# GpSimd's order in the mixture-of-experts stage: the gathers for expert e+3 issued ahead of the scatters of expert e

## The chip, the cores and the metric

One core of a Trainium2 chip (trn2). The metric is the device time of one execution in microseconds (us), as the median of several runs. All arithmetic is float32 at the interface; the products run on pairs of float32r values (a high and a low part).

## What is computed

A vision tower of three parts on 64 images: patches with layer norms and a linear map (64 x 37 = 2,368 tokens of width 192), attention with relative positions, and a feed-forward part with 8 experts, of which each token takes 2. The change lies in the last part. Of its reference, cut:

```python
logits = xf @ Wg                                   # xf: 2368 x 192
topv, topi = jax.lax.top_k(logits, 2)
w = jax.nn.softmax(topv, axis=-1)
order = jnp.argsort(-w[:, 0])                      # tokens by priority
...                                                # slot: expert and place, up to cap = 740 per expert
buf = jnp.zeros((E * cap + 1, C)).at[slot].set(xf[tok_rep])
h = gelu(einsum('ecd,edh->ech', buf_e, W1) + b1)   # 192 -> 768
out = einsum('ech,ehd->ecd', h, W2) + b2           # 768 -> 192
y = zeros((T, C)).at[tok_rep].add(out_flat[slot] * (w_ord * keep)[:, None])
h = h + y
```

## The kernel before

The kernel is written engine by engine, each with its own list of instructions and semaphores between them; no scheduler moves anything. Up to some 427 us it makes the tokens, the attention and the routing. What routing leaves is `gid`, the token number of every slot (8 experts x 6 tiles of up to 128 slots, 740 in all for each expert), and `routed_rows` in DRAM, a row of 196 words for each token: its 192 values and its routing weights. The sums that become the output are in DRAM too, in `running_sums` (`sums`), which starts with the rows after attention.

The expert stage then runs through experts e = 0 to 7, with two buffers (e % 2) for the rows `xe`, for the routing weights `wsel` and for the results `ye`:

- **GpSimd** (queue of its own for indirect DMAs) issues `gather(e)` (L1704 to L1715): six DMAs, one a tile, that fetch the rows of expert e from `routed_rows` to `xe`. It issues `scatter(e)` (L1717 to L1740): six DMAs that add `ye` to `running_sums`. For the last expert it first gathers the sums of its tokens to `acc` (L1726), and the scatter then stores finished rows to `out` (L1735).
- **TensorE**, pass e: `hidden(e)` (L947, 60 products of 370 columns), `expert_rows(e+1)` (L926, the transposes of the next expert's rows, from `xe`, which count `s_xep` up), `results(e)` (L970 and L972, for six tiles).
- **ScalarE**: GELU into `hf` and `hTh` (L1135, L1138), the weighted output bias `b2w` (L1144), the high parts of weights and rows (L1113, L1124, L1118).
- **VectorE**, pass e: `hidden_low` (L1549 for the low part of W2, then L1554 and L1555 for `hTh` and `hTl`), `rows_low` (L1531, L1533), `results` (L1572 and L1579 write `ye` and count `s_ye` up tile by tile; L1525 and L1526 for the low part of W1 stand between them), and then `routing(e+1)` (L1539 to L1544), which makes `wsel` for the next expert from its rows in `xe` and counts `s_wsel` up.
- **SP** loads the weights of the next expert when the low parts of the present ones are made, and behind the scatters of expert 6 copies all of `running_sums` to `out` (L616).

The waits that matter for the order on GpSimd: `gather(e)` for e >= 2 waits until `s_xep` and `s_wsel` have reached e-1 (L1708, L1709), that is until the transposes and the routing of expert e-2 have read the same half of `xe`. `scatter(e)` waits, once, until all 6e scatters before have landed (`s_ys`, L1722), since two experts can add to one row, and then tile by tile for `ye` (`s_ye`, L1732). VectorE's `results(e)` waits until the scatters of e-2 have landed (L1563), since they read the same half of `ye`. In front of the loop at L1751 stand `gather(0)`, the clearing of `acc`, `gather(1)` and `gather(2)`.

Of the kernel before, what the change touches and what calls it, by code (L numbers as in the profile page):

```python
# [92 lines left out]
def tile_rows(i):  # L93
    return min(128, CAP - 128 * i)


def build(nc, x, ln1_g, ln1_b, W_lin, b_lin, ln2_g, ln2_b, pos_embedding, cls_token,
# [7 lines left out]
    with ExitStack() as ctx:  # L105
# [1496 lines left out]
        def _(pool):  # L1602
# [101 lines left out]
            def gather(e):  # L1704

                p = e % 2
                if e >= 2:
                    pool.wait_ge(s_xep, e - 1)  # L1708
                    pool.wait_ge(s_wsel, e - 1)  # L1709
                for n in range(NT):  # L1710
                    r = tile_rows(n)
                    p_.indirect_dma_start(xe[0:r, p, n, :], None, xr_dram,  # L1712
                                          bass.IndirectOffsetOnAxis(ap=gid[0:r, e, n:n + 1], axis=0),
                                          bounds_check=B * T - 1, oob_is_err=False
                                          ).then_inc(s_ex[p] if e else s_one[n], 16)  # L1715

            def scatter(e):  # L1717

                if e == 0:
                    pool.wait_ge(s_h2, 80)  # L1720
                else:
                    pool.wait_ge(s_ys, 16 * NT * e)  # L1722
                if e == E - 1:
                    for n in range(NT):
                        r = tile_rows(n)
                        p_.indirect_dma_start(acc[0:r, n, :], None, sums,  # L1726
                                              bass.IndirectOffsetOnAxis(ap=gid[0:r, e, n:n + 1], axis=0),
                                              bounds_check=B * T - 1, oob_is_err=False).then_inc(s_one[n], 16)
                    pool.wait_ge(s_out, 16)
                for n in range(NT):  # L1730
                    r = tile_rows(n)
                    pool.wait_ge(s_ye, e * NT + n + 1)  # L1732
                    at = bass.IndirectOffsetOnAxis(ap=gid[0:r, e, n:n + 1], axis=0)
                    if e == E - 1:
                        p_.indirect_dma_start(out, at, ye[0:r, e % 2, n, :], None, bounds_check=B * T - 1,  # L1735
                                              oob_is_err=False).then_inc(s_ys, 16)
                    else:
                        p_.indirect_dma_start(sums, at, ye[0:r, e % 2, n, :], None,  # L1738
                                              bounds_check=B * T + NT * 128 - 1, oob_is_err=True,
                                              compute_op=ALU.add).then_inc(s_ys, 16)  # L1740
# [8 lines left out]
            gather(2)  # L1749
            pool.wait_ge(s_acc0, 1)  # L1750
            for e in range(E):  # L1751
                scatter(e)
                if e + 3 < E:
                    gather(e + 3)


# [57 lines left out]
```

## Time and profile before

| | us |
|---|---|
| median of 3 runs | 634.29 (633.77 to 634.34) |
| the profiled execution | 634.66 |
| its span in the trace | 632.9 |
| TensorE products busy | 525.9 (83%) |
| VectorE busy | 437.8 (69%) |
| ScalarE busy | 257.9 (41%) |
| GpSimd busy | 217.3 (34%) |
| all 42 scatters with add, L1738 | 74.7, 1.78 each |
| all 48 gathers, L1712 | 52.3, 1.09 each |

Times are counted from the start of the span. A DMA on GpSimd counts as busy for the time of its issue, not of its transfer. PE is TensorE, DVE VectorE, ACT ScalarE and POOL GpSimd. The idle time in brackets is that of the engine just before, with what ended it. The expert stage covers the last 205 us. Where the text says "period", it is the time between the same instruction of two experts.

### The profile page before, as it was taken

To read this page: it belongs to the slowest core of one execution; us is meant where nothing else is said; L and a number is where in the kernel's file an instruction comes from. 1 tells how busy PE (TensorE), PEld (TensorE's weight loads), DVE (VectorE), ACT (ScalarE), POOL (GpSimd) and SP (SyncE) were. 2 spreads that over 40 slices of the span, in tenths; PEclk is the share of its full clock that TensorE was granted. 3 is DMA by queue.
4 is the path that set the end of the run, shared out by engine and by line. 5 is a ranking of instruction groups with operands and counts; after the bars stand their busy time and mean duration, and the time that the engine had idled before them with its cause. 6 is when DMAs were issued, how large, how long until landed. Compare 5 with 4: busy or idle time off the path is not lost.

```text
span 632.9 us, 12213 instructions
## 1 busy us (share of the span) xinstructions
PE 525.9 (83%) x4206; PEld 497.9 (79%) x4206; DVE 437.8 (69%) x1028; ACT 257.9 (41%) x410; POOL 217.3 (34%) x204
## 2 busy tenths in 40 slices
PE   5989338999999999999999743353999999999983
PEld 4979338989989989989999632222999999999982
DVE  6829754777786776776776656593578778777853
ACT  1322404442542542442443114400855865685560
POOL 0147611112012012022021020017577788787364
PEclk9998759999999999999999585555899999999997
DMA  9799572201201202102102046203364565376251
GB/s 200 162 230 240 160 138 51 50 19 33 49 10 39 49 4 46 43 6 49 35 15 49 2 114 170 77 1 101 108 146 115 123 154 123 84 166 150 21 164 33
DMA packets 61498, 55.85 MB, mean 88 GB/s; under 512 B 28693, under 2 KB 52053, under 8 KB 60671
## 3 DMA queue, kind: packets, MB, share of 16 engines
q1 hardware_dynamic: 52319, 46.92, 29.8%
q0 software_dynamic: 9152, 8.59, 8.1%
q8 instruction: 14, 0.23, 0.2%
q14 instruction: 13, 0.11, 0.1%
HBM read 40.21 MB, written 18.27 MB: 92 GB/s over the span
## 4 chain that ended last, share of the span: by engine, by line
PE 46%; DVE 14%; ACT 13%; issue 9%; SPq 5%; DMA 5%; POOL 4%; DVEq 2%; POOLq 1%; ACTq 0%
PE PS L972 7%; PE PS L715 6%; PE PS L738 6%; PE PS L694 5%; ACT wide L1009 4%; PE PS L970 4%; ACT hTh L1138 3%; PE PS L947 2%; DMA wide<-x 2%; PE PS L731 2%; DVE hTl L1555 2%; PE PS L729 2%; PE PS L730 2%; PE PS L722 2%; SPq L469 2%
## 5 line engine op out<-in xcount | busy, mean ns | idle before, releaser
L1606 POOL TENSOR_TENSOR rs<-ve,nhalf 111x1 f32<-111x1 f32 (+2 forms) x37 | 24.6, 664 | 268.0 <-DVE ve L1286 195.4
L1738 POOL DMA_INDIRECT running_sums<-ye,gid x42 | 74.7, 1780 | 36.2 <-DVE ye L1579 27.1
L972 PE MATMUL PS<-w2hl,hTh 128*128 128x384 f32 (+1 forms) x288 | 82.8, 357 | 0.0
L970 PE MATMUL PS<-w2hl,hTl 128*128 128x192 f32 (+1 forms) x288 | 73.6, 256 | 3.9 <-DVE hTl L1555 3.9
L947 PE MATMUL PS<-xeT,w1h 128*128 128x370 f32 x288 | 65.9, 338 | 2.9 <-issue 2.9
L1555 DVE TENSOR_TENSOR hTl<-hf,hTh 128x740 fp32r<-128x740 f32 x48 | 44.6, 928 | 26.3 <-ACT hTh L1138 25.1
L1712 POOL DMA_INDIRECT xe<-routed_rows,gid x48 | 52.3, 1089 | 26.7 <-issue 13.9
L970 PEld LDWEIGHTS PS<-w2hl,hTl 128*128 128x128 f32 (+1 forms) x288 | 53.8, 187 | 6.4 <-issue 5.5
L947 PEld LDWEIGHTS PS<-xeT,w1h 128*128 128x128 f32 x288 | 52.1, 194 | 3.1 <-issue 3.1
L972 PEld LDWEIGHTS PS<-w2hl,hTh 128*128 128x128 f32 (+1 forms) x288 | 53.1, 184 | 0.5
L694 PE MATMUL PS<-xT,wh 128*128 128x222 f32 x264 | 47.3, 290 | 5.5 <-DVE xT L1300 5.5
L947 PE MATMUL PS<-xeT,w1l 128*128 128x370 f32 x192 | 49.0, 337 | 0.0
L1135 ACT ACTIVATE hf<-PS,b1s 128x740 f32<-128x740 f32 x48 | 42.0, 876 | 6.3 <-PE PS L947 3.9
L694 PEld LDWEIGHTS PS<-xT,wh 128*128 128x128 f32 x264 | 38.2, 200 | 7.9 <-issue 7.8
L715 PE MATMUL PS<-wide 111*111 111x96 f32 x352 | 39.7, 276 | 0.0
L653 PE MATMUL PS<-narrow 128*128 128x192 f32 x216 | 38.8, 331 | 0.0
L715 PEld LDWEIGHTS PS<-wide 111*111 111x111 f32 x352 | 38.0, 190 | 0.7
L1317 DVE SCALAR_TENSOR_TENSOR wide<-PS,ind,wide 111x296 f32<-111x296 f32 x66 | 34.6, 524 | 5.2 <-issue 2.0
L653 PEld LDWEIGHTS PS<-narrow 128*128 128x128 f32 x216 | 35.5, 194 | 0.5 <-issue 0.5
L729 PE MATMUL PS<-woh,oTh 128*111 128x192 f32 x132 | 34.2, 259 | 0.9 <-DVE oTl L1347 0.9
L947 PEld LDWEIGHTS PS<-xeT,w1l 128*128 128x128 f32 x192 | 35.0, 193 | 0.0
L694 PE MATMUL PS<-xT,wl 128*128 128x222 f32 x176 | 34.9, 281 | 0.0
(218 smaller groups left out, 1236.0 us busy)
## 6 DMA issues: line engine op xcount, KB each, us to landing
wide<-x SPq DMA_DIRECT2D x12, 576.0 KB, 13.8
w1r<-L_ffn_W SPq DMA_DIRECT2D x16, 384.0 KB, 4.9
rel_scores<-wide SPq DMA_DIRECT2D x66, 73.0 KB
w2r<-L_ffn_W SPq DMA_DIRECT2D x8, 576.0 KB, 4.4
w1r<-L_ffn_W SPq DMA_DIRECT2D x16, 192.0 KB, 4.6
wide<-rel_scores SPq DMA_DIRECT2D x22, 111.0 KB, 2.2
out<-running_sums SPq DMA_DIRECT2D x1, 1776.0 KB, 7.6
narrow<-L_tok_pos_embedding SPq DMA_DIRECT2D x6, 288.0 KB
```

Of the source, the lines that this page charges most:

```text
L653: last = pe.matmul(PS[:, 4 + u % 4, 0:D], xTt[:, u % 2, c, :], W_cen[:, c, :], start=(c == 0), stop=(c == PC - 1))
L694: last = pe.matmul(PS[:, bank, (m % 2) * G2:(m % 2 + 1) * G2], lhsT, xT[:, b_, :], start=(nth == 0 and m % 2 == 0), stop=(nth == len(BLOCK ...
L715: last = pe.matmul(heads(4 - 2 * g, V)[:, j, :], pT[:, g, j * G:(j + 1) * G], v_sb[:, g, h * V:(h + 1) * V], start=(j % HB == 0), stop=Tru ...
L729: pe.matmul(PS[0:G, g, 0:D], oTh[:, g, at], woh[:, c, :], start=(c == 0), stop=False)
L738: last = pe.matmul(PS[0:G, 2 * g + n, 0:HB * V], xT[:, b_, g * G:(g + 1) * G], (wh, wl)[w][:, b_, at:at + HB * V], start=(nth == 0), stop= ...
L947: last = pe.matmul(PS[:, hidden_bank(c) + n, 0:HALF], (w1h, w1l)[hl][:, b_, w], xeT[:, b_, n * HALF:(n + 1) * HALF], start=(nth == 0), sto ...
L970: pe.matmul(PS[0:n, bank, 0:D], hTl[:, c, at], w2hl[:, c, 0, :], start=(c == 0), stop=False, skip_group_check=True)
L972: last = pe.matmul(PS[0:n, bank, 0:2 * D], hTh[:, c, at], both(w2hl[:, c, :, :]), start=False, stop=(c == HC - 1), skip_group_check=True)
L1135: last = nc.scalar.activation(hf[:, c % 2, :].rearrange("p (a n) -> p a n", a=2), src, ACT.Gelu, bias=b1s[:, p, c:c + 1])
L1555: v.tensor_tensor(hTl[:, c, :], hf[:, c % 2, :], hTh[:, c, :].bitcast(F32), ALU.subtract).then_inc(s_hl, 1)
L1712: p_.indirect_dma_start(xe[0:r, p, n, :], None, xr_dram, bass.IndirectOffsetOnAxis(ap=gid[0:r, e, n:n + 1], axis=0), bounds_check=B * T - ...
L1738: p_.indirect_dma_start(sums, at, ye[0:r, e % 2, n, :], None, bounds_check=B * T + NT * 128 - 1, oob_is_err=True, compute_op=ALU.add).then ...
```

## The change

In the loop over experts GpSimd issues `gather(e+3)` first and `scatter(e)` second; before it was the other way round. For e = 5, 6 and 7 there is no expert e+3, and the loop is as it was. No instruction, wait or buffer is added or taken away.

```diff
             pool.wait_ge(s_acc0, 1)
             for e in range(E):
-                scatter(e)
                 if e + 3 < E:
                     gather(e + 3)
+                scatter(e)
```

The list of GpSimd at the loop's start, before. L1712 are gathers, five tiles of 128 rows and one of 100; L1738 are scatters; `routing_weights_ready` is `s_wsel`, `xeT_psum` is `s_xep`, `y_scaled` is `s_ye` and `y_scattered` is `s_ys`.

```order
L1738 DMA running_sums<-ye,gid 3136x192 [waits y_scaled,rows_with_attention_stored,sums_cleared]
L1738 DMA running_sums<-ye,gid 3136x192 [waits y_scaled] x5
L1712 DMA xe<-routed_rows,gid 128x196 [waits routing_weights_ready,xeT_psum]
L1712 DMA xe<-routed_rows,gid 128x196 x4
L1712 DMA xe<-routed_rows,gid 100x196
L1738 DMA running_sums<-ye,gid 3136x192 [waits y_scaled,y_scattered]
```

The same place in the change:

```order
L1712 DMA xe<-routed_rows,gid 128x196 [waits routing_weights_ready,xeT_psum,sums_cleared]
L1712 DMA xe<-routed_rows,gid 128x196 x4
L1712 DMA xe<-routed_rows,gid 100x196
L1738 DMA running_sums<-ye,gid 3136x192 [waits y_scaled,rows_with_attention_stored]
L1738 DMA running_sums<-ye,gid 3136x192 [waits y_scaled] x5
L1712 DMA xe<-routed_rows,gid 128x196 [waits routing_weights_ready,xeT_psum]
```

The six gathers of expert 3, with their wait for the routing of expert 1, have come in front of the scatters of expert 0, and so on for each expert up to 4.

The end of GpSimd's list, as the difference. The first two rows are the scatters of expert 5, those with a + belong to expert 6 by their place, and L1726 is the gather of `acc`:

```order
 L1738 DMA running_sums<-ye,gid 3136x192 [waits y_scaled,y_scattered]
 L1738 DMA running_sums<-ye,gid 3136x192 [waits y_scaled] x5
+L1738 DMA running_sums<-ye,gid 3136x192 [waits y_scaled,y_scattered]
+L1738 DMA running_sums<-ye,gid 3136x192 [waits y_scaled] x5
 L1726 DMA acc<-running_sums,gid 128x192 [waits y_scattered]
 L1726 DMA acc<-running_sums,gid 128x192 x4
```

Before, the gathers of expert 7 stood between the scatters of experts 4 and 5; now the scatters of 4, 5 and 6 follow one another with nothing between. The lists of the other engines are the same in both.

## Rows read from the trace of the kernel before

**Rows 1.** Windows: stretch, length, busy us of each engine, clock, DMA share, GB/s.

```profile
461.40:483.60 22.20, 21.89 (x145) 21.52 (x145) 16.95 (x32) 14.55 (x20) 17.03 (x12) 1.00 0.60 136
...
594.60:609.20 14.60, 14.60 (x95) 14.54 (x94) 11.07 (x23) 8.65 (x14) 9.91 (x7) 1.00 0.36 39
```

**Rows 2.** Waits, 455 to 633 us: total us, times, longest.

```profile
POOL running_sums L1738 <- DVE ye L1579: 27.1, 12, 9.8
...
PE PS L970 <- DVE hTl L1555: 3.9, 8, 1.6
```

**Rows 3.** Timeline of VectorE, the last wsel in two passes: start, us, instruction.

```profile
468.43 0.17 DVE L1544 TENSOR_TENSOR wsel<-wsel,valid 128x6 f32<-128x6 f32 x1
...
557.84 0.17 DVE L1544 TENSOR_TENSOR wsel<-wsel,valid 128x6 f32<-128x6 f32 x1 [0.17 <-issue]
```

**Rows 4.** Timeline of GpSimd, first and last issues of groups.

```profile
474.10 1.11 POOL L1712 DMA_INDIRECT xe<-routed_rows,gid  x1 [0.30 <-issue]
...
480.76 1.05 POOL L1712 DMA_INDIRECT xe<-routed_rows,gid  x1 [0.30 <-issue]
...
505.82 1.83 POOL L1738 DMA_INDIRECT running_sums<-ye,gid  x1 [1.82 <-DVE ye L1579]
...
516.59 2.03 POOL L1738 DMA_INDIRECT running_sums<-ye,gid  x1 [0.31 <-issue]
...
550.28 1.82 POOL L1738 DMA_INDIRECT running_sums<-ye,gid  x1 [1.83 <-DVE ye L1579]
...
559.86 2.14 POOL L1738 DMA_INDIRECT running_sums<-ye,gid  x1 [0.30 <-issue]
562.31 1.10 POOL L1712 DMA_INDIRECT xe<-routed_rows,gid  x1 [0.30 <-issue]
...
569.46 1.05 POOL L1712 DMA_INDIRECT xe<-routed_rows,gid  x1 [0.30 <-issue]
572.50 1.83 POOL L1738 DMA_INDIRECT running_sums<-ye,gid  x1 [1.99 <-DVE ye L1579]
...
582.84 2.04 POOL L1738 DMA_INDIRECT running_sums<-ye,gid  x1 [0.31 <-issue]
594.69 1.81 POOL L1738 DMA_INDIRECT running_sums<-ye,gid  x1 [9.81 <-DVE ye L1579]
...
604.29 1.82 POOL L1738 DMA_INDIRECT running_sums<-ye,gid  x1 [0.30 <-issue]
609.18 1.75 POOL L1726 DMA_INDIRECT acc<-running_sums,gid  x1 [3.08 <-DMA running_sums<-ye,gid]
```

**Rows 5.** The chain that ended last, 566 to 633 us: start, us, what.

```profile
604.29 4.08 DMA running_sums<-ye,gid
...
608.41 0.54 issue
...
609.18 7.04 DMA acc<-running_sums,gid
```

**Rows 6.** Timeline of both engines, VectorE L1549 and the GpSimd issue next to it.

```profile
442.30 1.35 DVE L1549 TENSOR_TENSOR w2hl<-w2r,w2hl 128x1152 fp32r<-128x1152 f32 x1
...
442.52 2.01 POOL L1712 DMA_INDIRECT xe<-routed_rows,gid  x1 [0.30 <-DVE wsel L1544]
...
468.65 1.36 DVE L1549 TENSOR_TENSOR w2hl<-w2r,w2hl 128x1152 fp32r<-128x1152 f32 x1
...
469.12 2.32 POOL L1738 DMA_INDIRECT running_sums<-ye,gid  x1 [0.30 <-issue]
...
602.42 1.56 POOL L1738 DMA_INDIRECT running_sums<-ye,gid  x1 [0.30 <-issue]
...
602.44 1.37 DVE L1549 TENSOR_TENSOR w2hl<-w2r,w2hl 128x1152 fp32r<-128x1152 f32 x1
```

**Rows 7.** Windows of 2 us near the end, columns as in Rows 1.

```profile
620.00:622.00 2.00, 2.00 (x15) 1.75 (x14) 1.78 (x6) 0.00 (x0) 1.42 (x2) 1.00 0.14 49
...
624.00:626.00 2.00, 0.00 (x0) 0.00 (x0) 0.00 (x0) 0.00 (x0) 1.39 (x3) 0.54 0.16 53
```

## The prediction

> **What bounds the kernel now.** I read the page first, then the busy time by stretch, the waits of GpSimd, its timeline beside VectorE's, and last the chain of waits. TensorE is busy for 83% of the span, and in the expert stage the whole time: a pass over one expert lasts 22.2 us (572.50 less 550.28, the first scatters of 5 and of 4, rows 4), and 21.9 of them are TensorE [rows 1]. GpSimd gathers and scatters under this cover. Its only long waits are for `ye`, 27.1 us in all [rows 2], so as long as its list of a pass fits into 22.2 us it costs nothing. What is not covered is the end: in the last stretches the chain goes from the scatters of expert 6 (six issues), over their landing, to the gather of `acc` and the stores [rows 5]. Whatever moves the last scatter of expert 6, which starts at 604.29 [rows 4], moves the end by as much.
>
> **What the change moves.** Nothing is added or taken away: 30 gathers (experts 3 to 7) go ahead of 30 scatters (experts 0 to 4). The point is what the gather waits for. gather(e+3) wants `s_wsel` at e+2, and that is counted up by routing(e+1), which VectorE runs behind all of results(e). Before, this was no wait, since the scatters of e ended long after it: wsel ends at 468.60 in the pass of expert 0 [rows 3], and gather(3) begins at 474.10 [rows 4]. Now GpSimd can't begin the scatters of e when the first `ye` is there (550.28 for expert 4, some 8 us before wsel ends at 558.01, rows 3 and 4), but idles for wsel, issues six gathers and then scatters. Behind the wait stand the six scatters of e, and behind these (through `s_ys`) those of e+1, and results(e+2) on VectorE.
>
> **Experts 0 to 3: nothing.** By the times worked out below for expert 4, less four periods, the scatters of expert 0 start near 479 and land near 493. results(2) waits for them and begins a few us ahead of 505.82, where its first scatter starts [rows 4], so some 9 us of cover are left. If that cover were gone, each us more would stop VectorE and then TensorE. The gathers come 4 to 5 us earlier than before and are wanted by TensorE more than a pass later. The loads on SP wait for VectorE and ScalarE only; they meet other scatters than before, with several us of room before their use. GpSimd's list of a pass, from the first issue of a scatter to the end of the gathers, is 20.2 us (550.28 to 569.46 plus 1.05, rows 4), so the new order too comes round in 22.2 us: price 0, up to 0.5 us if a pass overruns.
>
> **Experts 4 to 6: the bill.** Up to now the scatters of 4, 5 and 6 began with their `ye`, at 550.28, 572.50 and 594.69 [rows 4]. Now:
> - *Wsel.* routing(5) ends at 558.01 [rows 3]; it lost some 0.5 us to gaps there, so 557.5 to 558.0.
> - *Gather(7).* From the first to the end of the last such issue take 7.7 us (474.10 to 481.81) or 8.2 us (562.31 to 570.51) [rows 4]. Between a signal and the first issue lie 0.8 us (from the landing at 604.29 + 4.08 = 608.37 to 609.18, rows 5). So undisturbed the scatters of 4 begin at 557.5 + 0.8 + 7.7 + 0.3 = 566.3.
> - *Disturbance.* The w2hl subtraction L1549 starts 0.05 us behind wsel (468.60 and 468.65, rows 3 and 6) and takes 1.36. An issue of GpSimd that starts while it runs ends late by what is left of it: 2.01 us for a gather that takes 1.0 otherwise, 2.32 for a scatter that takes 1.56; an issue that started 0.02 us ahead of it lost nothing [rows 6]. Gather(7) now starts in just this place: its first issue can't do its work before 557.5 + 0.05 + 1.36 = 558.9 and ends near 560.0, and five more at 1.3 give 566.5, with the subtractions of `hTl` (0.93 us each, six in a pass) in the way of one or two of them. I take 567.8 for the first scatter of 4; bounds 566.3 and 569.0.
> - *Scatters of 4.* From first to last issue: 10.34 us for expert 5 (and within 0.02 us of it for 0, 1 and 3), 9.58 and 9.60 for experts 4 and 6 which met fewer subtractions, 10.77 for expert 2 [rows 4]. Taken: 10.3, so the last starts at 578.1.
> - *The new wait.* scatter(5) waits until all of 4 has landed. Before, six gathers and idle time lay between two groups and this wait never showed; now nothing lies between them, as there is no gather(8). The price is in the chain: 4.08 us from the start of a group's last scatter to its landing, 0.8 more to the next issue [rows 5]. Scatters of 5: 578.1 + 4.9 = 583.0, long after `ye` of 5, which let them start at 572.50 before. Their last starts at 593.3.
> - *Scatters of 6.* 593.3 + 4.9 = 598.2 in place of 594.69: the wait for landing has taken the place of the wait for `ye`. Last one: 598.2 + 10.3 = 608.5 in place of 604.29, so **4.2 us late**. Here 0.7 is more of disturbance than now (10.3 for 9.6), 3.5 is the late start.
> - *The tail* moves with it. The gather of `acc` lands 7.04 us behind its issue [rows 5] beside the 1,776 KB copy that the same signal releases, as now. Its first issue takes 1.75 us for 1.0 [rows 4]; the 0.75, which I put down to a subtraction L1555, may fall away, which helps only if the copy isn't what holds it: 0 to -0.7. TensorE works until just after 622 before [rows 7], the last 3.6 us on the fifth and sixth tile of expert 7 (half a pass for six tiles is 1.8 us each). These wait for `ye` of earlier tiles, which now comes 4.2 us later, so TensorE idles ahead of them. From 624 to 626, some 2 us after its last product, the granted clock is 0.54, after 1.00 while it worked [rows 7]: for most of that stretch the lower level, 1.2 for 2.4 GHz. The two tiles could so take twice as long, most of it under GpSimd's stores at 1.3 us: 0 to +1. Together +0.3.
>
> Sum: **+4.5 us**. The profiled execution took 634.66 us (span 632.9), so 639.2; against the median of 634.29, which is 0.4 below it, 638.8. With every lower bound the last scatter starts at 566.3 + 9.6 + 4.9 + 9.6 + 4.9 + 9.6 = 604.9, or +0.6; with every upper one at 569.0 + 10.8 + 4.9 + 10.8 + 4.9 + 10.8 = 611.2, or +6.9, and the tail puts up to 1 on top.
>
> **The Trainium skill against the trace.** The rows show plain two-input subtractions holding GpSimd's issues up [rows 6]. The Trainium skill (SBUF — State Buffer, Who interferes with whom) agrees that a VectorE instruction with two SBUF inputs contends with a GpSimd one that reads SBUF and that the first to issue wins; but it infers of the writing of descriptors that tensor_tensor does not stall it and that copies and casts do. By that inference the 2.32 us scatter would not be there, only casts could hold an issue up, and the sum would be +0.6 to +2. The row decides for me that subtractions do; rival A is what is left if something else, tied to the old places, makes the long issues.
>
> **The rivals.**
> - *A, no collisions in the new places.* For it: the scatters of 4 and 6 now run nearly free of them. Against: the long issues fall on running subtractions in every pass. The chain alone is left: +0.6 for the start, up to +2 with one or two collisions. Chance 0.12, half of it within 1.3 us.
> - *B, cover hides it.* The landing is shorter than 4.08 behind the first groups, or the gathers start earlier than I read the wait; the scatters of 6 then again begin with `ye`, at 594.69: 0. Each late us must be taken off twice 4.1 + 0.8 and the disturbances, 3.5 in all. Chance 0.04. That the order changes but the waits make it the old one is ruled out: GpSimd's list in the change has the gathers in front.
> - *C, faster.* VectorE's subtractions of `hTl` release TensorE's second products (3.9 us of idle time over eight experts, rows 2). If scatter issues, at 1.56 us, hold VectorE there more than gathers, at 1.0, the new places free it: up to 0.3 us a pass for six passes, -1.8, and with the least bill of +0.6 it is 633.1. It decides from 0.1 us a pass on, if the bill is the least one. Against: the pass of expert 4, where wsel and w2hl are visibly late, still takes 22.2 us. Chance 0.04.
> - *D, a pass overruns.* GpSimd needs more than 22.2 us for gathers, scatters and the wait behind L1549, and each pass starts later: 0.5 us over four passes, +2 on the forecast, 641.2. Chance 0.12.
>
> **How the numbers follow.** The forecast (+2 to +6.5) has 0.68. The range goes from 635.2 (+0.9, most of A) to 641.2 (+6.9, the upper bounds and much of D); B, C and the rest of D are outside. A measurement of this kernel can tell about 0.2%, 1.3 us, from no change: faster is C with 0.03; same is B, half of A and a rest of C, 0.10; slower 0.87.
>
> **What would show it.** In the profile after: GpSimd idle before the first gather of each pass, ended by wsel on VectorE, for some 27 us in place of the waits for `ye`; the first gather some 1.6 to 2 us long; scatters of 4 from near 568, of 5 from near 583 and of 6 from near 598, the last two after a wait for the landing of `running_sums`; passes of 22.2 us as before; `acc` issued near 613.6. The forecast is wrong if the scatters of 6 start at 594.7, or if the passes themselves grow.

## The result, and the profile after

| | before | after |
|---|---|---|
| median of 15 runs, us | 634.29 (632.11 to 638.54) | 639.94 (637.16 to 644.04) |
| the profiled execution: span | 632.9 | 638.5 |
| expert stage: first issue of gather(0) to the end of the span | 205.3 | 209.9 |

The ratio of the times is 1.0092, with a 95% interval of 1.0066 to 1.0118: the change makes the kernel 0.66 to 1.18% slower, 4.2 to 7.5 us; the medians are 5.65 apart. Forecast were 638.8 and +4.5 us, with a range from 635.2 to 641.2.

The unchanged part ahead of the expert stage took from 425.4 to 428.6 us over the traces of this study. A difference of spans therefore holds up to 3 us that no edit has made. The stage itself is not quite fixed either: two traces of the changed kernel differ in it by 0.8 us (e8). Below, traces are compared by the length of the expert stage, and a place in it is given as its distance from the first issue of gather(0) (427.60 before, 428.58 after): "at 140.5 in the stage".

GpSimd's timeline of the changed kernel; start, length, instruction, in brackets the idle time before and what ended it:

```profile
470.45 1.46 POOL L1712 DMA_INDIRECT xe<-routed_rows,gid  x1 [15.62 <-DVE wsel L1544]
...
477.75 1.05 POOL L1712 DMA_INDIRECT xe<-routed_rows,gid  x1 [0.30 <-issue]
479.11 1.63 POOL L1738 DMA_INDIRECT running_sums<-ye,gid  x1 [0.30 <-issue]
...
559.55 1.78 POOL L1712 DMA_INDIRECT xe<-routed_rows,gid  x1 [2.67 <-DVE wsel L1544]
...
567.74 1.05 POOL L1712 DMA_INDIRECT xe<-routed_rows,gid  x1 [0.30 <-issue]
569.10 1.76 POOL L1738 DMA_INDIRECT running_sums<-ye,gid  x1 [0.30 <-issue]
...
579.34 1.59 POOL L1738 DMA_INDIRECT running_sums<-ye,gid  x1 [0.30 <-issue]
583.91 1.58 POOL L1738 DMA_INDIRECT running_sums<-ye,gid  x1 [2.98 <-DMA running_sums<-ye,gid]
...
593.63 1.59 POOL L1738 DMA_INDIRECT running_sums<-ye,gid  x1 [0.30 <-issue]
598.22 1.59 POOL L1738 DMA_INDIRECT running_sums<-ye,gid  x1 [3.00 <-DMA running_sums<-ye,gid]
...
608.54 1.59 POOL L1738 DMA_INDIRECT running_sums<-ye,gid  x1 [0.31 <-issue]
613.10 1.67 POOL L1726 DMA_INDIRECT acc<-running_sums,gid  x1 [2.97 <-DMA running_sums<-ye,gid]
...
624.45 1.03 POOL L1735 DMA_INDIRECT out<-ye,gid  x1 [3.07 <-DVE ye L1579]
...
631.29 1.01 POOL L1735 DMA_INDIRECT out<-ye,gid  x1 [0.63 <-issue]
```

These rows stand against [rows 4]. The first row is the new wait: 15.62 us of idle time until wsel of the pass of expert 0, then the gathers of expert 3 and only then, at 479.11, the scatters of expert 0, whose first ye has been there since about 462. From 559.55 on comes the part that counts: gather(7), 8.19 us from first to last issue, the scatters of 4 from 569.10 to 579.34, then 2.98 us of idle time ended by the landing of `running_sums`, the scatters of 5, 3.00 us of idle time ended in the same way, the scatters of 6, the gather of `acc`, and the six stores.

Who waited for whom, 455 to 640 us (total, times, longest), against [rows 2]:

```profile
POOL xe L1712 <- DVE wsel L1544: 24.8, 5, 15.6
...
POOL running_sums L1738 <- DMA running_sums<-ye,gid: 6.0, 2, 3.0
```

The 27.1 us of waits for ye have become 24.8 us for wsel, and 6.0 us in two waits for a landing that did not exist before. The end of the chain, against [rows 5]:

```profile
608.54 3.74 DMA running_sums<-ye,gid
612.34 0.54 issue
613.10 8.20 DMA acc<-running_sums,gid
621.42 0.36 DVE b2w L1570
```

The landing of the last scatter takes 3.74 us from the start of its issue (4.08 before, where the issue itself took 1.82 for 1.59), that of `acc` 8.20 (7.04 before). The copy of the sums to `out`, which starts 0.8 us ahead of the gather of `acc`, takes 1.2 us longer as well; its row before and after:

```profile
out<-running_sums SPq DMA_DIRECT2D x1, 1776.0 KB, 7.6
...
out<-running_sums SPq DMA_DIRECT2D x1, 1776.0 KB, 8.8
```

The last number is us from issue to landing.

The windows near the end, in columns as in [rows 7]:

```profile
620.00:622.00 2.00, 0.00 (x0) 0.00 (x0) 0.50 (x2) 0.00 (x0) 1.07 (x2) 0.94 0.29 94
...
624.00:626.00 2.00, 2.00 (x9) 2.00 (x9) 1.78 (x6) 0.00 (x0) 1.24 (x2) 0.50 0.00 0
```

From 620 to 622 TensorE is idle. It begins its last two tiles at 623.57, after 3.9 us of idle time, and from 624 to 626 the granted clock is 0.50, the level of 1.2 GHz.

The stage is 4.62 us longer. By its parts: the last scatter of 6 comes at 180.0 in place of 176.7 (+3.3), the step from it to the first issue of the gather of `acc` is 4.56 in place of 4.89 (-0.3), from there to the first store 11.35 in place of 10.19 (+1.2), from the first to the last store 6.84 in place of 6.53 (+0.3), and the rest to the end of the span 7.2 in place of 7.0 (+0.2).

### The profile page after: what moved, and what is told of

The parts are those of the page before. It is cut to its first block, busy times and chain, and to the rows that moved or that the text cites. A ratio compares the mean times of both kernels' runs of the same rounds, so it can differ in the third digit from the quotient of the medians.

```text
span 638.5 us, 12213 instructions
## 1 busy us (share of the span) xinstructions
PE 527.3 (83%) x4206; PEld 499.0 (78%) x4206; DVE 437.6 (69%) x1028; ACT 258.0 (40%) x410; POOL 214.9 (34%) x204
## 4 chain that ended last, share of the span: by engine, by line
PE 47%; DVE 14%; ACT 13%; issue 8%; DMA 5%; SPq 5%; POOL 4%; DVEq 2%; POOLq 0%; ACTq 0%
PE PS L972 8%; PE PS L715 6%; PE PS L738 6%; PE PS L694 5%; ACT wide L1009 4%; PE PS L970 4%; ACT hTh L1138 3%; DMA wide<-x 2%; PE PS L947 2%; DVE hTl L1555 2%; PE PS L731 2%; PE PS L729 2%; PE PS L730 2%; PE PS L722 2%; SPq L469 2%
## 5 line engine op out<-in xcount | busy, mean ns | idle before, releaser
L972 PE MATMUL PS<-w2hl,hTh 128*128 128x384 f32 (+1 forms) x288 | 84.9, 363 | 0.0
L1738 POOL DMA_INDIRECT running_sums<-ye,gid x42 | 69.3, 1650 | 18.2 <-issue 11.3
L1712 POOL DMA_INDIRECT xe<-routed_rows,gid x48 | 55.6, 1157 | 50.0 <-DVE wsel L1544 25.1
```

The costliest lines, as they stand in the source:

```text
L972: last = pe.matmul(PS[0:n, bank, 0:2 * D], hTh[:, c, at], both(w2hl[:, c, :, :]), start=False, stop=(c == HC - 1), skip_group_check=True)
L1712: p_.indirect_dma_start(xe[0:r, p, n, :], None, xr_dram, bass.IndirectOffsetOnAxis(ap=gid[0:r, e, n:n + 1], axis=0), bounds_check=B * T - ...
```

## The experiments

The theory was the one of the forecast. Only the end of the stage pays: gather(7) waits for wsel and pushes the scatters of 4 back, the scatters of 5 and 6 queue behind landings, and GpSimd's issues are stretched by VectorE's subtractions. The rivals were that each of the five swaps costs its share, that the order itself costs, and that casts rather than subtractions hold the issues up. Times are medians of 10 to 15 runs against the kernel before on the same chip. Since the runs of one kernel spread by several us, the traces are read where the intervals don't decide. One trace has its own chance in it: in two traces of the changed kernel the first scatter of 6 stands 1.4 us and the end of the stage 0.8 us apart, so a difference of that size between two kernels is shown only where the rows name its cause. The two diffs of e1 and e2 are against the change.

| kernel | ratio to before, 95% | stage, us | first scatter of 4, of 5, of 6 in the stage |
|---|---|---|---|
| before | | 205.3 | 122.7, 144.9, 167.1 |
| the change | 1.0092 (1.0066 to 1.0118) | 209.9 | 140.5, 155.3, 169.6 |
| e1, last swap undone | 1.0018 (0.9984 to 1.0053) | 206.4 | 132.0, 152.9, 168.1 |
| e2, last swap alone | 1.0044 (1.0011 to 1.0076) | 207.6 | 139.4, 154.3, 169.1 |
| e3, early release of xe | 1.0004 (0.9975 to 1.0033) | 205.1 | 129.2, 145.0, 166.8 |
| e4, no wait for landings | 1.0018 (0.9986 to 1.0049) | 205.5 | 140.5, 152.6, 167.1 |
| e5, no subtractions | 0.9968 (0.9936 to 1.0001) | 204.8 | 138.2, 153.1, 167.0 |
| e6, copy after acc (old order) | 1.0021 (0.9992 to 1.0051) | 208.1 | 122.7, 144.9, 167.1 |
| e7, one small clear | 1.0030 (0.9997 to 1.0063) | 207.5 | 139.5, 154.5, 169.1 |
| e8, the change again | 1.0056 (1.0025 to 1.0088) | 210.7 | 140.4, 155.3, 171.0 |
| e9, one longer clear | one run | 210.6 | 140.8, 155.3, 171.8 |
| e10, TensorE held back | one run | 214.5 | 140.6, 155.5, 171.1 |
| e11, TensorE kept busy | one run | 209.8 | 140.5, 155.3, 169.6 |

### e1: the last swap undone

```diff
-                if e + 3 < E:
+                if e < 4:
                     gather(e + 3)
                 scatter(e)
+                if e == 4:
+                    gather(e + 3)
```

> The change, but for expert 4 alone scatter(4) is issued ahead of gather(7) again; the other four swaps stay. Theory (the bill is run up at the end: gather(7) waits for wsel, pushes scatter(4) back, and scatters 5 and 6 queue behind landings): scatter(4) waits for the landing of scatter(3) until about 560, gather(7) comes behind it near 571 and takes the idle time ahead of scatter(5), scatter(5) starts near 580 and lands near 594, scatter(6) starts with its ye or at most 0.5 us behind. Time as before the change, 0 to +0.7 us. Rival (each swap costs its share through the collisions with VectorE's subtractions and the load on the passes): four of five swaps are left, so +4.5 of the +5.6 us.

Measured: a stage of 206.4, 1.1 us longer than before in place of 4.6, and a ratio of 1.0018, whose interval holds 0 and shuts out +4.5 us. GpSimd's timeline of e1, the last scatter of 3, the first of 4, the first gather of expert 7, and the first scatters of 5 and of 6:

```profile
552.62 1.59 POOL L1738 DMA_INDIRECT running_sums<-ye,gid  x1 [0.30 <-issue]
558.20 1.75 POOL L1738 DMA_INDIRECT running_sums<-ye,gid  x1 [3.98 <-DMA running_sums<-ye,gid]
...
570.27 1.89 POOL L1712 DMA_INDIRECT xe<-routed_rows,gid  x1 [0.30 <-DVE ye L1579]
...
579.07 1.98 POOL L1738 DMA_INDIRECT running_sums<-ye,gid  x1 [0.30 <-issue]
...
594.24 1.61 POOL L1738 DMA_INDIRECT running_sums<-ye,gid  x1 [2.93 <-DMA running_sums<-ye,gid]
```

The scatters of 4 wait for the landing of those of 3, and then gather(7) fills time that is there. With four of five swaps in place, most of the loss is gone: the rival of equal shares falls. The 1.1 us are some more than the 0 to 0.7 expected. From the last issue of 3 to the first of 4 it took 558.20 - 552.62 = 5.6 us, where I had 4.9, and with a group of 5 of 10.65 us scatter(6) came 1.0 late. So the swap of expert 3, without that of expert 4, is not quite free either: it pushes scatter(3) back, and scatter(4) then waits for its landing, at 132.0 in place of 122.7.

### e2: the last swap alone

```diff
-                if e + 3 < E:
+                if e == 4:
                     gather(e + 3)
                 scatter(e)
+                if e < 4:
+                    gather(e + 3)
```

> The old order, but gather(7) ahead of scatter(4): one swap of five. Theory: the whole loss, +5 to +6 us, with scatter(4) from about 568, scatter(5) from about 583 and scatter(6) from about 598. Rival (each swap its share): about +1.1 us.

Measured: a stage of 207.6, that is +2.3, and a ratio of 1.0044 (0.7 to 4.8 us). That is not the +5 to +6 of the theory. Against the +1.1 of the rival the interval of the runs decides nothing; the scatters of 4, 5 and 6 at 139.4, 154.3 and 169.1, close to those of the change (140.5, 155.3, 169.6), do. The last scatter of 6 comes at 178.7, +2.0. The scatters of 4 start at 139.4 in place of 140.5 and take 9.4 in place of 10.2 us, those of 6 take 9.6 in place of 10.3; and the copy at the end lands in 7.6 us in place of 8.8. Gather(7) begins 0.2 us earlier in the stage than in the change, and the place where the two traces part is its fourth issue. In the change, VectorE and GpSimd:

```profile
564.18 0.93 DVE L1555 TENSOR_TENSOR hTl<-hf,hTh 128x740 fp32r<-128x740 f32 x1 [1.49 <-ACT hTh L1138]
...
564.28 1.70 POOL L1712 DMA_INDIRECT xe<-routed_rows,gid  x1 [0.30 <-issue]
```

and in e2:

```profile
563.47 0.97 DVE L1555 TENSOR_TENSOR hTl<-hf,hTh 128x740 fp32r<-128x740 f32 x1 [1.52 <-ACT hTh L1138]
...
563.48 0.99 POOL L1712 DMA_INDIRECT xe<-routed_rows,gid  x1 [0.30 <-issue]
```

In the change the issue starts 0.10 us after the subtraction and takes 1.70; in e2 it starts 0.01 us after it and takes 0.99. All that follows on GpSimd is another 0.7 us later in one kernel than in the other and meets other subtractions. So the swap of expert 4 is enough for the waits, but how long the chain behind it becomes depends on such encounters. Of the 2.3 us that are missing to the change, 1.2 lie at the last scatter of 6, 0.5 between the first gather of `acc` and the first store, and 0.3 each in the stores and behind them.

### e3: the gather released earlier

```diff
+                v.tensor_copy(tails[:, p], xe[:, p, :, D:D + 3]).then_inc(s_tl, 1)
...
-                t = lambda n: xe[:, p, :, D + n]
+                dve.wait_ge(s_tl, e + 1)
+                t = lambda n: tails[:, p, :, n]
...
-                    pool.wait_ge(s_wsel, e - 1)
+                    pool.wait_ge(s_tl, e - 1)
```

The first line stands at the end of `rows_low`, the next in `routing`, the last in `gather`.

> The change with all five swaps, but VectorE copies the three routing words of each row of xe to a small tile right behind rows_low(e+1), routing reads that tile, and the gather waits for the copy instead of wsel (no other buffer or order changes). Theory (it is the wait for wsel that pushes the scatters back, not the order): gather(e+3) starts about 8 us earlier in the pass, scatter(4) near 560 to 561, scatter(6) with its ye; 0 to +0.8 us against the kernel before. Rival (the order itself costs, by gathers in the way of the scatters or by collisions): still +3 us or more.

Measured: 1.0004, a stage of 205.1. The first gather of expert 7 and the first scatters of 4 and of 6:

```profile
546.51 1.10 POOL L1716 DMA_INDIRECT xe<-routed_rows,gid  x1 [1.41 <-DVE tails L1537]
...
554.64 1.65 POOL L1742 DMA_INDIRECT running_sums<-ye,gid  x1 [0.31 <-issue]
...
592.25 1.82 POOL L1742 DMA_INDIRECT running_sums<-ye,gid  x1 [9.43 <-DVE ye L1583]
```

Gather(7) starts at 121.1 in the stage in place of 131.0, 9.9 us earlier where 8 were expected, the scatters of 4 at 129.2 (about 133 expected), and those of 6 at 166.8, with their ye. All five swaps are in place and cost nothing. The order is harmless; the wait in front of the gather is what costs.

### e4: no wait for the landings

```diff
+                elif e == 5:
+                    p_.indirect_dma_start(sums5, at, ye[0:r, e % 2, n, :], None,
+                                          bounds_check=B * T + NT * 128 - 1, oob_is_err=True,
+                                          compute_op=ALU.add).then_inc(s_y5, 16)
```

and scatter(5) doesn't wait for a landing, scatter(6) waits for those of experts 0 to 4, the gather of `acc` waits for both semaphores, and the copy on SP for the landings of experts 0 to 4 and 6. The share of expert 5 is missing from the output.

> The change, but the scatters of expert 5 add into a tensor of their own in DRAM with a semaphore of their own, so they need not wait for the landing of scatter(4), nor scatter(6) for theirs; the share of expert 5 is missing from the output. Everything else, the late gather(7) too, stays. Theory (each landing between two groups costs 4.9 us in place of 0.3): scatter(5) starts near 581, right behind the last of scatter(4), ends near 592, scatter(6) starts with its ye at about 595; 0 to +1 us. Rival (the landings are hidden and the late start of scatter(4) and the collisions alone make the loss): +4 us or more.

Measured: 1.0018, a stage of 205.5, +0.2. The last scatter of 4, the first of 5 (L1748, to the tensor of its own) and the first of 6:

```profile
578.15 1.59 POOL L1752 DMA_INDIRECT running_sums<-ye,gid  x1 [0.30 <-issue]
580.05 2.73 POOL L1748 DMA_INDIRECT sums_of_expert<-ye,gid  x1 [0.30 <-issue]
...
594.56 1.82 POOL L1752 DMA_INDIRECT running_sums<-ye,gid  x1 [0.85 <-DVE ye L1583]
```

The scatters of 4 are as late as in the change (140.5), those of 5 start 1.9 us behind the last issue of 4 in place of 4.6, and those of 6 start with their ye. Without the two landings the late gather(7) costs nothing: the theory holds, as expected.

### e5: no subtractions

```diff
-                v.tensor_tensor(w2hl[:, :, 1, :], w2r[:, :, :], w2hl[:, :, 0, :].bitcast(F32), ALU.subtract
-                                ).then_inc(s_w2l, 1)
+                v.memset(w2hl[:, :, 1, :].bitcast(F32), 0.0).then_inc(s_w2l, 1)
...
-                    v.tensor_tensor(hTl[:, c, :], hf[:, c % 2, :], hTh[:, c, :].bitcast(F32), ALU.subtract
-                                    ).then_inc(s_hl, 1)
+                    v.memset(hTl[:, c, :].bitcast(F32), 0.0).then_inc(s_hl, 1)
```

and the two of `w1l` likewise, in the order of the change. The low parts are missing from the output.

> The change, with VectorE's two-input subtractions L1549, L1555, L1525 and L1526 replaced by clears of the same tiles (no SBUF input, nearly the same length), so the low parts of weights and hidden values are missing from the products; the casts L1554 stay, and so do all waits. Theory (issues of GpSimd are held up by running two-input subtractions): nearly every scatter issue takes 1.55 to 1.6 us, each group 9.3 to 9.6 from first to last (10.2, 9.7 and 10.3 for experts 4, 5 and 6 in the change), the first gather of a pass 1.0 to 1.1; scatter(4) starts 1.5 us earlier in the stage and the last scatter of 6 some 2.5 to 3.5 us earlier, so about +1 to +2 us is left of the stage's +4.6. Rival (casts and copies hold them up, plain subtractions do not, as the Trainium skill infers): groups and bill stay within 0.5 us of the change.

Measured: 0.9968, a stage of 204.8. Every scatter group takes 9.4 to 9.5 us from first to last issue. VectorE and GpSimd together; the last three rows are the first and the last scatter of 4 and the first of 6:

```profile
557.57 1.02 DVE L1548 MEMSET w2hl<- 128x1152 f32 x1 [0.61 <-issue]
...
557.85 1.10 POOL L1709 DMA_INDIRECT xe<-routed_rows,gid  x1 [3.04 <-DVE wsel L1543]
...
559.26 1.39 POOL L1709 DMA_INDIRECT xe<-routed_rows,gid  x1 [0.31 <-issue]
...
559.28 0.48 DVE L1552 CAST hTh<-hf 128x740 fp32r<-128x740 f32 x1
...
566.33 1.65 POOL L1735 DMA_INDIRECT running_sums<-ye,gid  x1 [0.31 <-issue]
...
575.77 1.59 POOL L1735 DMA_INDIRECT running_sums<-ye,gid  x1 [0.31 <-issue]
...
595.19 1.59 POOL L1735 DMA_INDIRECT running_sums<-ye,gid  x1 [2.86 <-DMA running_sums<-ye,gid]
```

The gather issue of 557.85 starts in the middle of the clear of `w2hl` and takes 1.10 us; the same issue in the change, in the middle of the subtraction, takes 1.78. So a subtraction holds an issue up, and a clear doesn't: the rival, by which only casts would, falls. Casts do so too. The issue of 559.26, with the cast L1552 right behind its start, takes 1.39; this row alone is weak, since another of e5 that begins 0.02 us ahead of a cast (496.97) takes 1.00, but in the change the issues of 476.13 and 498.41, which begin 0.09 and 0.14 us after a cast, take 1.32 and 1.27. The whole loss is gone, more than the theory had (+1 to +2): the scatters of 4 start at 138.2, and 9.4 + 5.5 and 9.5 + 4.4 us later (5.5 and 4.4 from the last issue to the first of the next group) those of 6 start at 167.0, just where their ye would have let them. The clears are also shorter than the subtractions (0.68 for 0.93 us, 1.02 for 1.36), and wsel comes about 1.3 us earlier in the stage (128.6 for 129.9), so not all of it is the encounters. Of the 2.6 us by which the scatters of 6 start earlier than in the change, about half is this 1.3; without it they would start near 168.3 by an estimate from these places, 1.2 later than their ye, which is the kind of remainder that the theory had.

### e6: the copy behind acc, in the old order

```diff
             sp.wait_ge(s_ys, 16 * NT * (E - 1))
+            sp.wait_ge(s_one[0], 32)
```

> The kernel before, but SP starts the 1,776 KB copy of the sums to out only when the first tile of acc has landed, not with the landing of scatter(6). Theory (acc and the copy share the DMA engines, and acc, issued 0.8 us later, lands with the copy): alone, acc lands 2.7 to 4 us behind its issue in place of 7.0, but the copy then ends near 620 in place of 616, the stores to out wait for it and start near 620.7 in place of 619.4: +1 to +2 us. Rival (acc takes 7 us by itself): acc lands as late as before, the copy ends near 624, +4 us or more.

Measured: 1.0021, a stage of 208.1, +2.8, where +1 to +2 were expected. Its chain:

```profile
602.65 3.97 DMA running_sums<-ye,gid
...
607.44 3.53 DMA acc<-running_sums,gid
...
611.03 8.72 DMA out<-running_sums
```

Alone, the first tile of `acc` lands 3.53 us behind its issue. So the 7.04 us of [rows 5] come from the copy beside it. A gather of `acc` that is issued 0.7 us faster gains nothing: in e1 and e4 its first issue takes 1.10 us for 1.75, and the first store still comes 10.2 us after it, as before. The copy took 8.7 us here, which is why the bill is above the +1 to +2.

### e7 and e9: a small shift in phase

```diff
+                    if e == E - 1 and n == 1:
+                        p_.memset(speck[:, :], 0.0)
```

`speck` is 128x1 in e7 and 128x384 in e9. The line is put into e2, between the first two issues of gather(7).

> The one swap of experiment e2 (gather(7) ahead of scatter(4), all else in the old order), with one clear of a 128x1 scratch tile on GpSimd between the first and the second issue of gather(7). In e2 the fourth issue began in the same 0.1 us as a subtraction and got through; in the change it began 0.1 us behind one and lost 0.7. Theory (a small shift in phase decides on collisions, and these make the difference between the two stages, +2.3 and +4.6): the clear costs 0.1 to 0.4 us by itself but the fourth issue is held up, scatter(4) is 1.0 to 1.5 us later in the stage than in e2, its group 10.2 in place of 9.4, and the last scatter of 6 is 0.8 to 2 us later. Rival (the difference comes from the other four swaps): the last scatter of 6 is only 0.1 to 0.4 us later than in e2.

> As e7, with a longer clear (128x384) in place of the 128x1 one, which had vanished in the gap between two issues; it should shift the second and later issues of gather(7) by 0.1 to 0.5 us against e2. Theory: the fourth issue then starts inside the subtraction and takes about 1.6 us for 1.0, the scatters of 4 start 0.9 to 1.5 us later in the stage than in e2 (139.4), as in the change (140.4 to 140.5), and meet more subtractions (10.2 in place of 9.4). Rival (no bifurcation): scatter(4) moves by the clear alone, 0.1 to 0.5 us, and its group stays at 9.4.

e7 failed as a test: the clear ran in the 0.3 us between the two issues, the fourth issue again began 0.01 us after the subtraction and took 1.00, and the stage was that of e2 (207.5). e9 with the longer clear, GpSimd and VectorE:

```profile
560.42 0.73 POOL L1714 MEMSET speck<- 128x384 f32 x1
...
560.87 0.93 DVE L1556 TENSOR_TENSOR hTl<-hf,hTh 128x740 fp32r<-128x740 f32 x1
...
561.31 1.37 POOL L1715 DMA_INDIRECT xe<-routed_rows,gid  x1 [0.16 <-issue]
...
564.30 1.29 POOL L1715 DMA_INDIRECT xe<-routed_rows,gid  x1 [0.30 <-issue]
...
568.55 1.64 POOL L1741 DMA_INDIRECT running_sums<-ye,gid  x1 [0.30 <-issue]
```

The second issue (561.31) now starts inside a subtraction and takes 1.37, the fourth (564.30) inside a cast and takes 1.29. The first scatter of 4 comes at 140.8 in place of 139.4: +1.35 us, of which about 0.7 is the clear and an earlier difference of 0.1, and the rest the two encounters. Its group took 9.9 and not the 10.2 expected, that of 5 took 11.2 (10.3 in e2), and the stage is 210.6, 3.0 longer than that of e2. A shift of 1.35 us has become 3.0 at the end. It wasn't exactly the place I had named. For the scatters of 4 the amount is of the kind expected, and the rival (0.1 to 0.5 us, the group unchanged at 9.4) falls. The growth behind them is not shown to come from the shift: e9 is one run, and the changed kernel's own two traces part in the same place, the group of 5, by as much (9.7 and 11.2, next section).

### e8: the change again

> The changed kernel, once more as it is. Theory: in the stage the same pattern of issues as in its first trace (scatter(4) 140.5, scatter(5) 155.3, scatter(6) 169.6 us behind the first gather), since VectorE and GpSimd are locked in phase by wsel; the copy of the sums to out lands in 7.6 us, as in all other kernels, and not in the 8.8 of that trace, so the stage is some 1.2 us shorter than then. Rival: the copy is slow again (8.8), because it starts at another point of the last pass.

Measured: 1.0056 (1.6 to 5.6 us), a stage of 210.7. The scatters of 4 and 5 start at 140.4 and 155.3, as before, but those of 5 took 11.2 us in place of 9.7 and those of 6 9.6 in place of 10.3, so that scatter(6) began 1.4 later: the pattern is locked up to gather(7) and the scatters of 4, and not behind the landing. The first issue of 5 makes the difference. VectorE and GpSimd in the first trace, the GpSimd row is that of 583.91 above:

```profile
583.88 1.00 DVE L1555 TENSOR_TENSOR hTl<-hf,hTh 128x740 fp32r<-128x740 f32 x1
```

and in e8:

```profile
582.12 0.93 DVE L1555 TENSOR_TENSOR hTl<-hf,hTh 128x740 fp32r<-128x740 f32 x1
...
582.23 2.28 POOL L1738 DMA_INDIRECT running_sums<-ye,gid  x1 [3.05 <-DMA running_sums<-ye,gid]
```

0.03 us behind the start of the subtraction the issue takes 1.58 us, 0.11 us behind it 2.28, and the group then ends 1.4 us later in the stage. The kernel is the same. The copy took 9.0 us, so the theory about it falls: the 8.8 of the first trace was no single event.

### e10 and e11: TensorE at the end

```diff
             hidden(E - 1, False)
+            pe.wait_ge(s_out, 16)
             results(E - 1)
...
+                        for c in range(24):
+                            pe.matmul(PS[:, 0, 0:2 * D], hTh[:, c % HC, 0:128], both(w2hl[:, c % HC, :, :]),
+                                      start=True, stop=True, skip_group_check=True)
```

The first is the edit of e10, the second that of e11, behind the fourth tile of expert 7; each is made in the change alone.

> The change, with TensorE held ahead of results(7) until the copy of the sums to out has landed, so that it is idle during the copy; the time grows by this. Theory (the copy takes 7.6 us where TensorE idles at its start and 8.7 to 9.0 where it is at work): 7.3 to 7.7 us from issue to landing. Rival (the slow copy comes from something else, such as chance or the order of transfers): 8.7 to 9.0 again.

> The change, with 24 further products of 384 columns into an unused PSUM bank behind the fourth tile of expert 7, so that TensorE does not idle while it waits for ye; output unchanged. Theory (the last two tiles run at the lower clock after the idle time, and the last stores wait for them): granted clock 1.00 up to the sixth tile, a pair of products 0.29 us in place of 0.53, the six stores to out 6.5 us from first to last in place of 6.8, stage 0.3 us shorter than the change. Rival: the stores are paced by GpSimd's issues alone, no difference.

e10: the copy took 7.6 us. By itself that would support the theory, but in e9 it took 7.7 with TensorE at work from before its start. What makes the copy take 7.3 to 7.7 us in seven traces (before, e1 to e5 and e7; with e9 and e10 nine) and 8.7 to 9.0 in four (the change, e6, e8, e11) stays open. It starts 180 to 182.5 us into the stage in the first seven and 183.7 to 185.0 in the four slow ones, but 184.7 and 186.1 in e10 and e9.

e11, windows in columns as in [rows 7]:

```profile
620.00:622.00 2.00, 2.00 (x13) 1.77 (x11) 1.77 (x6) 0.00 (x0) 0.00 (x0) 1.00 0.02 0
...
624.00:626.00 2.00, 1.49 (x11) 1.18 (x10) 1.85 (x6) 0.00 (x0) 1.56 (x2) 1.00 0.27 94
```

TensorE is at work from 620 to 622, and the granted clock is 1.00 for the last two tiles too, where it was 0.50. The six stores take 6.52 us from first to last in place of 6.84 (6.79 in e8), as expected; the stage is 209.8 in place of 209.9, as the landings and the copy (8.9 us) took 0.2 us longer here. So the lower clock costs 0.3 us, in the stores.

No version with the same result beat the kernel before. e3, the new order without its wait, is as fast, within 0.3%.

## Why the prediction was right

**What the gather waits for: right.** GpSimd waited 24.8 us for wsel (forecast about 27), and the first gather issue took 1.36 to 1.80 us (forecast 1.6 to 2). e3 shows that without this wait the order costs nothing.

**Experts 0 to 3 free: right for the passes, open for the size.** No pass grew. But e2 leaves these four swaps out and its stage is 2.3 us longer than before, not 4.6, and e1 leaves only them in and has 1.1. Of the 2.3 us between e2 and the change 1.2 lie at the last scatter of 6: with the swaps gather(7) met the subtractions otherwise, which the forecast had only as a range. The rest lies in the tail, beside a copy that nothing ties to the swaps. As two traces of one kernel part by 1.4 us at the first scatter of 6, a cost of these swaps of about 1 us is neither shown nor shut out. Rival D, a pass that overruns, didn't come: the five first gathers are 22.35, 22.23, 22.59 and 21.93 us apart.

**The chain at the end: right, one term too large.** In places of the stage: the first scatter of 4 was forecast at 140.2 (567.8) and came at 140.5, of 5 at 155.4 and 155.3, of 6 at 170.6 and 169.6, the last at 180.9 and 180.0. The forecast had +4.2 for it; +3.3 was measured. What was off is the group of 5, 9.7 us for the 10.3 taken (11.2 in e8), and the step over the landing, 4.6 for 4.9. That step is 5.5 behind the scatters of 4 in e2 and e5, 4.6 in the change; the last section has what the traces show of it. e4 shows that without these steps the bill is +0.2.

**The encounters: right, their share not separated.** With every lower bound the forecast had +0.6; e5, which has neither subtractions nor their length, has -0.5 in the whole stage and nothing at scatter(6). But e5 also has wsel 1.3 us earlier, so it shows that some 2.6 us less are enough to lose nothing, and only about half of that is encounters taken away. The +3.3 are the waits for landings as the frame, which e4 shows to be needed for the loss, and a late start and stretched issues that use up what the frame leaves.

**Subtractions or only casts.** The Trainium skill (SBUF — State Buffer, Who interferes with whom) infers that a tensor_tensor doesn't stall the writing of descriptors. e5 decides against it for these indirect DMAs: 1.10 us beside a clear, 1.78 beside the subtraction. Rival A, no collisions in the new places, has fallen with the issues there: 1.78 and 1.70 us in gather(7), 2.24 in the scatters of 4.

**The tail: the mis-sized term.** I took +0.3 for it, made of 0 to -0.7 for the first issue of `acc` and 0 to +1 for TensorE's clock. The clock was there, +0.3 (e11). The first part was wrong in kind: `acc` lands with the copy (e6), and the copy took 1.2 us longer, which no term of mine had. The other traces bear it out: from the first gather of `acc` to the first store it is 11.4 to 11.5 us in the change, e8 and e11, with a copy of 8.8 to 9.0, and 10.1 to 10.3 before and in e1, e3, e4, e5 and e9, with one of 7.5 to 7.7. In e2 and e7 it is 10.8 to 10.9 with a copy of 7.6 and 7.3, and VectorE waits there for the second tile of `acc` too (0.55 and 0.85 us). The tail as a whole grew by 1.35 us (+1.2, +0.3 and +0.2 less 0.3 for the step ahead of `acc`), where +0.3 was forecast. Without the slower copy +3.5 is left of the +4.6. Why the copy is slower is not shown.

**The number: near by luck in part.** +4.5 was forecast, and the trace has +4.6, but the chain came 0.9 lower than its term and the tail 1.05 higher, and the two misses cancel. By the runs it is +5.65 in the medians of the result, and 1.6 to 5.6 in e8. The mechanism is what was right.

**Rivals B and C.** The scatters of 6 didn't start with their ye in the change (B), and no pass became shorter (C).

## What to carry to other kernels

When a step is moved ahead on an in-order queue, look first at what it waits for: the whole queue behind it inherits that wait, and here a gather that may start 10 us earlier (e3) makes the same order free. Slack in the middle of a pipeline says nothing about its last rounds, where a wait for a landing that other work had always covered appears bare. And where two engines disturb each other by encounters, a difference of less than 0.1 us in a start can be followed by more than 1 us further down, in two runs of one kernel (e8), so such a term belongs into the range, not only into the sum, and one trace does not measure it.

## What was not expected of the hardware

- An indirect DMA issue on GpSimd that starts 0.01 us after a VectorE subtraction of 0.93 us takes 0.99 us, one that starts 0.10 us after it 1.70 (e2 and the change). Over the 13 traces of this study, all 34 issues that start 0.05 to 0.14 us after a subtraction of two SBUF tiles take at least 0.65 us longer than such an issue alone (1.0 us for a gather, 1.56 for a scatter), and none of the 169 that start between 0.20 us ahead of one and 0.02 us after it loses more than 0.2; at 0.03 and 0.04 us both occur. Beside a clear of the same tile nothing is lost (1.10 for the first issue of a group), beside a cast 0.3 to 0.4 us is (e5, e9).
- The same 1,776 KB copy from DRAM to DRAM takes 7.3 to 7.7 or 8.7 to 9.0 us; by what is open.
- The step from the last issue of six scatters with add to the first issue behind their landing was mostly 4.4 to 4.9 us. Where it was longer there are two kinds. In e3 (5.2), behind those of 6 in e1 (5.1) and behind those of 5 and 6 in e9 (5.3 and 5.1), the last issue itself had been held up (2.02 to 2.39 us for 1.59), and the idle time behind it was 2.9 to 3.1 us as elsewhere. In four cases the landing was late: behind the scatters of 3 in e1 and of 4 in e2, e5 and e7 the idle time until it was 3.9 to 4.0 us, and the step 5.5 to 5.6. In exactly these four the last scatter was issued 1.0 to 1.3 us after the last of SP's four loads of `w1r`; in all others whose landing GpSimd waited for at least 2.9 us after any load of weights (2.88 in the change), and the idle time was 2.8 to 3.1. That the loads delay the landing is suggested by this and was not tried.
